# Routed experts: 43 tiles written out on TensorE, with the last expert's weights awaited at the nineteenth

## The diff under test

The number of routed tiles is computed and is 43 instead of 44, the largest number that 4608 pairs and eight experts can need. TensorE's loop over routed tiles is unrolled by the program that builds the kernel. The wait for the eighth expert's weights stands ahead of the nineteenth routed tile (tile 36) instead of the third (tile 20); the table's bound for the eighteen tiles ahead of it is the seventh expert. The load of that expert's gate and up weights begins when the shared expert's last gate and up product is done, and the load of its down weights when its last down product is. The other engines take the odd count over.

```diff
--- before.py
+++ after.py
@@ -70,7 +70,7 @@
 C13, C2 = W13 // STAGE, W2 // STAGE2
 CHUNKS_W = C13 + C2
 SHARED = EXPERTS - 1
-ROUTED_TILES = 44
+ROUTED_TILES = (2 * TILES * TILE + EXPERTS * (TILE - 1)) // TILE
 ROW = 2 * DIM + 4
 N144 = TILES * EXPERTS
 
@@ -709,6 +709,8 @@
                 for b in range(2):
                     sp.wait_ge(row_used, it * 2 + b + 1 + TILES)
                     load_row(it * 2 + 2 + b, b)
+            sp.wait_ge(row_used, ROUTED_TILES - 2 + TILES)
+            load_row(ROUTED_TILES - 1, 0)
 
 
         @block.gpsimd
@@ -850,10 +852,11 @@
                                             slot_rows[:, t, :], None).then_inc(scattered, 16)
                 pool.wait_ge(scattered, 16 * TILES * (k + 1))
 
-            pool.wait_ge(y_ps, TILES * UNITS)
-            for dst, rows, first, n in ((w13_all, 128, 0, 2 * W13), (w2_all, 128, 2 * W13, 2 * W2)):
+            for dst, first, n, used, count in ((w13_all, 0, 2 * W13, gu_ps, TILES * UNITS),
+                                               (w2_all, 2 * W13, 2 * W2, y_ps, TILES * UNITS)):
+                pool.wait_ge(used, count)
                 pool.dma_start(dst[:, SHARED * n:(SHARED + 1) * n],
-                               dram["parts"][SHARED, 0:rows, first:first + n]).then_inc(last_in, 16)
+                               dram["parts"][SHARED, :, first:first + n]).then_inc(last_in, 16)
 
             pool.wait_ge(y_read, TILES + 1)
             pool.dma_start(out[TOKENS - CHUNK:TOKENS, :].rearrange("(t p) d -> p t d", p=TILE),
@@ -868,7 +871,7 @@
                 pool.indirect_dma_start(out[:, :], bass.IndirectOffsetOnAxis(dest[:, m, 0:1], 0),
                                         orow[:, m % 2, :], None, compute_op=ALU.add).then_inc(y_stored[m % 2], 16)
             for b in range(2):
-                pool.wait_ge(y_stored[b], 16 * (ROUTED_TILES // 2))
+                pool.wait_ge(y_stored[b], 16 * ((ROUTED_TILES + 1 - b) // 2))
 
 
         @block.tensor
@@ -1220,29 +1223,24 @@
             pe.wait_ge(experts_in, 16 * 2 * SHARED)
 
             def expert_of(j):
-                return pe.value_load(tab[0:1, ds(j, 1)], min_val=0, max_val=EXPERTS - 1)
-
-            first = expert_of(1)
-            tile(TILES, 0, first, SHARED, lambda: turn_routed(1, 1))
-            tile(TILES + 1, 1, expert_of(2), first, lambda: turn_routed(0, 2))
-            pe.wait_ge(last_in, 32)
-            assert ROUTED_TILES % 4 == 0
-            with pe.Fori(0, ROUTED_TILES // 4 - 1) as it:
-                m = it * 4 + 2
-                e = [expert_of(m + 1)]
-                for i in range(4):
-                    tile(m + TILES + i, i % 2, e[i], e[i - 1] if i else lambda: expert_of(m),
-                         lambda: turn_routed(1 - i % 2, it * 2 + 2 + (i + 1) // 2),
-                         (lambda: e.append(expert_of(m + 2 + i))) if i < 3 else None)
-            n = TILES + ROUTED_TILES - 2
-            e0, e1 = expert_of(ROUTED_TILES - 1), expert_of(ROUTED_TILES)
-            tile(n, 0, e0, expert_of(ROUTED_TILES - 2), lambda: turn_routed(1, ROUTED_TILES // 2))
-            tile(n + 1, 1, e1, e0, None)
-            turn_hid(n + 1, 1)
-            down(n + 1, 0, e1)
-            turn_hid(n + 1, 2)
-            down(n + 1, 1, e1)
-            down(n + 1, 2, e1)
+                return pe.value_load(tab[0:1, 1 + j:2 + j], min_val=0,
+                                     max_val=SHARED - 1 if j < TILES else EXPERTS - 1)
+
+            e = [expert_of(0), expert_of(1)]
+            for j in range(ROUTED_TILES):
+                n, b = TILES + j, j % 2
+                if j == TILES:
+                    pe.wait_ge(last_in, 32)
+                more = j + 1 < ROUTED_TILES
+                tile(n, b, e[j], e[j - 1] if j else SHARED,
+                     (lambda: turn_routed((j + 1) % 2, (j + 1) // 2 + 1)) if more else None,
+                     (lambda: e.append(expert_of(j + 1))) if j and more else None)
+            n, last = TILES + ROUTED_TILES - 1, e[-1]
+            turn_hid(n, 1)
+            down(n, 0, last)
+            turn_hid(n, 2)
+            down(n, 1, last)
+            down(n, 2, last)
 
 
         @block.scalar
@@ -1442,14 +1440,14 @@
             turned(0, 0)
             tile(0, 0, first=True)
             tile(1, 1)
-            with act.Fori(1, (TILES + ROUTED_TILES) // 2 - 1) as it:
+            n = TILES + ROUTED_TILES - 1
+            assert n % 2 == 0
+            with act.Fori(1, n // 2) as it:
                 for b in range(2):
                     tile(it * 2 + b, b)
-            n = TILES + ROUTED_TILES - 2
-            tile(n, 0)
-            tile(n + 1, 1, more=False)
-            hid_copy(n + 1, 1)
-            hid_copy(n + 1, 2)
+            tile(n, 0, more=False)
+            hid_copy(n, 1)
+            hid_copy(n, 2)
 
 
         @block.vector
@@ -1866,7 +1864,9 @@
                 n = it * 2 + TILES
                 tile(n, lambda: finish(n - 1, 1, False, it - 1))
                 tile(n + 1, lambda: finish(n, 0, False, it))
-            finish(TILES + ROUTED_TILES - 1, 1, False, ROUTED_TILES // 2 - 1)
+            n = TILES + ROUTED_TILES - 1
+            tile(n, lambda: finish(n - 1, 1, False, ROUTED_TILES // 2 - 1))
+            finish(n, 0, False, ROUTED_TILES // 2)
 
 
 def kernel(**inputs):
```

## What the kernel has to compute

```python
def _L0_ffn_ref(x, input_ids, gate_w, gate_bias, w1, w2, w3, w1s, w2s, w3s):   # D = 192, I = 768, E = 8, K = 2
    def _expert(xf, W1, W2, W3):
        gate = jnp.minimum(xf @ W1, LIMIT)
        up = jnp.clip(xf @ W3, -LIMIT, LIMIT)
        return jax.nn.silu(gate) * up @ W2
    flat = x.reshape(-1, D)                                   # 2304 x 192
    scores = jnp.sqrt(jax.nn.softplus(flat @ gate_w))
    _, indices = jax.lax.top_k(scores + gate_bias, K)
    weights = jnp.take_along_axis(scores, indices, axis=1)
    weights = weights / jnp.clip(weights.sum(axis=-1, keepdims=True), 1e-06)
    combine = jnp.zeros((N, E)).at[jnp.arange(N)[:, None], indices].add(weights)
    y = _expert(flat, w1s, w2s, w3s)                          # the shared expert, all tokens
    ...                                                       # h: every expert on every token
    out_e = jnp.einsum('eti,eid->etd', h, w2)
    routed = jnp.einsum('etd,te->td', out_e, combine)
    return (y + routed).reshape(B, T, D)

h = _L0_tok_ref(x, ...)
h = h + _L0_attn_ref(_layernorm(h), ...)
h = h + _L0_ffn_ref(_layernorm(h), ...)
```

## Baseline

| | before |
|---|---|
| time, median of 3 runs | 933.55 us |
| the profiled execution: time / span | 938.66 / 936.9 us |
| TensorE matmul busy | 797.0 us (85%) |
| TensorE weight load busy | 486.7 us (52%) |
| VectorE busy | 682.9 us (73%) |
| ScalarE busy | 443.7 us (47%) |
| GpSimd busy | 416.9 us (44%) |
| gate and up matmuls (L1165), 930 | 234.3 us |
| down matmuls (L1184), 1116 | 128.0 us |
| TensorE's share of the chain that ended last | 70% |

### Profiler output for the unedited kernel

How to read it: one execution, slowest core, us unless ns; L and a number is a source line. 1 busy time by engine, 2 the same in 40 slices (tenths; PEclk the granted TensorE clock), 3 DMA queues, 4 the chain that set the end, 5 groups by cost and what they waited for, 6 DMA issues and landing times.

```text
span 936.9 us, 19981 instructions
## 1 busy us (share of the span) xinstructions
PE 797.0 (85%) x5702; PEld 486.7 (52%) x5703; DVE 682.9 (73%) x1473; ACT 443.7 (47%) x818; POOL 416.9 (44%) x468
## 2 busy tenths in 40 slices
PE   5999968679899787686887559999799999999994
PEld 5864423345577511111766536666566666666663
DVE  4677687833477587696576788989688888888884
ACT  1333356443233566777434425555355455455452
POOL 7589889940022788887002027600232223333332
PEclk9999987579999978798897579999999999999998
DMA  9634344410100144444505931230322222222211
GB/s 288 223 118 146 116 132 143 130 54 1 59 2 2 58 131 134 129 136 123 228 1 198 405 118 67 70 57 22 124 33 30 34 34 34 34 34 34 34 24 14
DMA packets 64830, 87.88 MB, mean 94 GB/s; under 512 B 12832, under 2 KB 51056, under 8 KB 63632
## 3 DMA queue, kind: packets, MB, share of 16 engines
q1 hardware_dynamic: 54016, 69.76, 23.1%
q0 software_dynamic: 9600, 14.93, 7.3%
q10 hardware_dynamic: 1168, 2.58, 1.0%
HBM read 53.74 MB, written 33.51 MB: 93 GB/s over the span
## 4 chain that ended last, share of the span: by engine, by line
PE 70%; DVE 15%; ACT 6%; issue 4%; DMA 2%; DVEq 0%; ACTq 0%; POOL 0%; POOLq 0%
PE psum L1165 21%; PE psum L1184 10%; PE psum L913 9%; PE psum L1174 4%; PE psum L496 3%; PE psum L507 2%; DVE arena_b L531 2%; PE psum L1109 2%; PE psum L883 2%; PE psum L1006 2%; PE psum L483 2%; PE psum L1053 1%; PE psum L1018 1%; PE psum L1146 1%; PE psum L394 1%
## 5 line engine op out<-in xcount | busy, mean ns | idle before, releaser
L1165 PE MATMUL psum<-arena,xT 128*128 (+1 forms) x930 | 234.3, 383 | 11.5 <-issue 6.5
L868 POOL DMA_INDIRECT out<-orow,dest x44 | 79.0, 1796 | 189.4 <-DVE orow L1847 178.4
L1425 ACT ACTIVATE arena_b<-psum 128x256 f32<-128x256 f32 x186 | 71.3, 383 | 183.0 <-PE psum L1165 158.8
L1833 DVE SCALAR_TENSOR_TENSOR arena_b<-arena_b 128x256 f16<-128x256 f32 x372 | 141.1, 421 | 14.2
L1165 PEld LDWEIGHTS psum<-arena,xT 128*128 128x128 f16 x930 | 86.8, 99 | 82.5 <-issue 15.9
L1184 PE MATMUL psum<-arena,hidT 128*128 (+1 forms) x1116 | 128.0, 248 | 0.9 <-ACT hidT L1430 0.9
L1430 ACT ACTIVATE hidT<-psum 128x512 f16<-128x512 f16 x186 | 110.8, 596 | 9.9 <-PE psum L1174 9.3
L1826 DVE TENSOR_SCALAR arena_b<-psum 128x256 f32<-128x256 f32 x186 | 78.8, 424 | 30.6 <-ACT arena_b L1425 28.0
L913 PE MATMUL psum<-arena 97*128 97x384 f32 (+1 forms) x288 | 99.8, 503 | 0.3 <-DVE arena_b L1599 0.3
L795 POOL TENSOR_TENSOR hidT<-stage,scale 128x512 f16<-128x512 f32 (+1 forms) x81 | 81.8, 1010 | 37.7 <-DMA stage<-in_w 32.8
L1184 PEld LDWEIGHTS psum<-arena,hidT 128*128 128x128 f16 x1116 | 90.6, 98 | 6.2 <-issue 1.3
(11 more groups left out here) (226 smaller groups left out, 1174.2 us busy)
## 6 DMA issues: line engine op xcount, KB each, us to landing
stage<-in_w SPq DMA_DIRECT2D x54, 256.0 KB, 2.9
arena<-parts SPq DMA_DIRECT2D x8, 1536.0 KB, 12.9
arena<-in_patches SPq DMA_DIRECT2D x18, 384.0 KB, 7.8
parts<-hidT SPq DMA_DIRECT2D x54, 128.0 KB, 2.4
parts<-stage SPq DMA_DIRECT2D x54, 128.0 KB, 2.5
stage<-in_w SPq DMA_DIRECT2D x27, 192.0 KB, 2.4
arena<-parts SPq DMA_DIRECT2D x8, 576.0 KB, 33.2
xrow<-slots SPq DMA_DIRECT2D x44, 96.0 KB, 1.9
```

What stands on the lines that cost most here:

```text
L868: pool.indirect_dma_start(out[:, :], bass.IndirectOffsetOnAxis(dest[:, m, 0:1], 0), orow[:, m % 2, :], None, compute_op=ALU.add).then_inc( ...
L1165: mm = pe.matmul(bank[u][:, :], xT16[:, b, k, :], w13_all[:, ds(e * 2 * W13 + w * W13 + h * 2 * HIDDEN + u * 512, 512)], start=(k, h, w) = ...
L1833: dve.scalar_tensor_tensor(out=dst, in0=sgate[:, u, :], scalar=SILU_LIMIT, in1=sup[:, u, :], op0=ALU.min, op1=ALU.mult).then_inc(hid_parts, 1)
```

## Timing with the edit

Run time went down by 2.8%.

| | before | after |
|---|---|---|
| time, median | 932.85 us (4 runs, 931.33 to 935.26) | 906.88 us (4 runs, 901.90 to 913.40) |
| ratio | | 0.9723, 95% interval 0.9658 to 0.9789 |
| profiled execution, time / span | 938.66 / 936.9 us | 907.12 / 905.3 us |
| tile 18 to tile 19 | 5.56 us | 5.57 us |
| tile 19 to tile 20 | 10.74 us | 5.56 us |

The kernel became 26.0 us faster. The interval of the ratio makes that 20 to 32 us, because single executions of one kernel lie far apart: 11.5 us in the four of the kernel after, and 13.5 us (925.87 to 939.34) in thirteen more of the kernel before. The two traces give more: the spans differ by 31.6 us, of which 2.5 us are from ahead of the change: tile 17 starts at 646.79 in the one and at 644.27 in the other, with nothing changed in TensorE's program before it.

The account below looks back on a forecast made before the run. TensorE was taken to bound the kernel where the change acts; about 6 us (wait), about 14 us (loop) and 5.68 us (dropped tile), 25.7 us in all, off 933.55 gave 908 us, range 901 to 915.

Parts of the forecast that it names:

- the wait for the last expert's weights: Ahead of tile 20: 5.02 us idle and a slow restart (group of five 2.16 us instead of 1.24) go, about 6 us.
- the dropped tile: One routed tile fewer on TensorE's path, claimed to be worth another 5.68 us.
- the loop's term: Routed loop: 24.08 us an iteration against 22.7 for four tiles of 5.68; 1.4 us a turn, about 14 us in ten.
- the pitch of 5.68 us: Routed tiles written out: each takes 5.68 us, like an iteration's second tile; 42 of them 238.6 us.
- The first tile of an iteration: Routed loop: the first tile takes 6.70 us against the second's 5.68, a loss of 1.02 us.
- the slow case: Written-out routed tiles: each of 42 loses 1.02 us, adding 43 us, 951 us in all; slower by over 0.5%: chance 0.04.
- Why the head costs: Head of each routed-loop turn: the expert number is read with nothing to hide it; 1.4 us a turn.
- The rival: Written-out routed tiles: TensorE can't be fed as fast as by a loop, 951 us; slower by over 0.5%: chance 0.04.

## Afterwards

### Why the prediction was right, and where a term was off

The change makes the kernel 26.0 us faster (932.85 to 906.88 us), where 25.7 us were predicted (908 us). The way and the parts held: the loop, the wait for the last expert's weights and the dropped tile all gave time back on TensorE's path. That the two numbers agree to 0.3 us is partly luck, since the measured one is only good to 20 to 32 us. By the traces, counted from tile 17 on, the gain is 29.1 us: the loop's term was too small by about 4 us, and two small costs that weren't foreseen, 1.5 us together, work against the change.

Between the start of tile 18 and the start of the last tile the kernel before took 264.15 us and the kernel after 233.52. The 30.6 us of difference are, by the distances between tiles: nine turns of the loop at 1.84 us, 16.6; the wait with the first turn behind it, 6.9; the dropped tile, 5.6; the first tile behind the loop, 1.6.

- **The main cause of the gain is the loop.** TensorE bounds this stage, and in the loop four tiles took 24.08 us where four plain ones take 22.24. Writing the routed tiles out, alone, took 17.9 us from the stage (920.8 us measured in full). The prediction had 14 us for it, ten turns at 1.4. A turn costs 1.84, and the prediction had no term for the loop's end: the first tile behind it, with two reads ahead of it, began 7.16 us behind the one before, 1.44 of them idle.
- **The step that failed is the pitch of 5.68 us.** The prediction took the second tile of an iteration as what every tile would take once written out, because the next expert's number has to be read in each. It measured 5.56 us in all of them: the read inside a tile is free there. In the loop without reads at its head the second tile takes 5.56 us too, so its 0.12 us more were a delay from the head that had not been made up. The third tile keeps most of its own (5.64 us, and 5.61 without the head's reads), which no run explains. Over 42 tiles the 0.12 us are 5 us. At 5.56 us the prediction had given 903 us.
- **The first tile of an iteration was misread, with little effect.** The prediction has 6.70 us for it, from the rows of the chain of waits; there the second tile's row begins 0.16 us late, and by the timeline it is 6.54 us. In the same way the stretch of 264.3 us is 264.15. So the first tile loses 0.86 us against the second and not 1.02, and the slow case of 42 such tiles would have been 36 us and not 43.
- **Why the head costs was only half right.** The prediction said that the expert's number is read there with nothing to hide it. Taking the reads and what hangs on them out of the loop's head brings an iteration to 22.29 us, so the jump itself is free. But the same two reads at every fourth tile of the program written out cost 0.23 us, not 1.4. Jump with reads costs 0.62 us an iteration, jump with address arithmetic 0.24, all three 1.84. It takes reads at the head of a loop with the next addresses computed from them. How they do it is not shown.
- **The wait was sized well.** About 6 us were predicted. Moved alone with the loop kept it gives 5.3 us, and in a program already written out it costs 6.7 us: 4.98 idle and the rest a restart at half the clock (granted clock 0.50 in the 2.4 us behind it, which is 1.2 of 2.4 GHz). By the Trainium skill, "TensorE: Matmul & The Clock Gate", section "The HAM clock gate", an idle array falls to 1.2 GHz; the trace agrees. The last expert's weights, loaded behind the running tiles, held up nothing: their load began at 649.9 us and tile 36, the first that waits for them, at 750.5. What made room for this is that the rows are sorted by expert. Every token goes to two different experts, so at least 2304 of the rows, eighteen tiles, are other experts', and the last expert's can't begin within them.
- **The dropped tile** gives one pitch, 5.56 us, as it was all on the path (5.68 predicted).
- **Not foreseen:** 0.55 us at tile 18, ahead of which two numbers are read in a row instead of one (that these are the reason was not tested), and 1.0 us at the end, where the addition of the second last tile took 5.12 us to land and the last one waits for it. Both are against the change. The second isn't bound to the change: from the start of the last tile's first product to the end it was 20.4 us before and 21.4 after, but 20.5 in the kernel with the same 43 tiles and reads at every fourth of them.
- **The rival** that a program written out can't be fed as fast as a loop (951 us) did not come true: 23 loads of 16 KB of code in 265 us instead of 5, and no idle time beside them.
- **Why the timed 26 and the 29 of the traces differ:** executions of one kernel differ by up to 13.5 us, and the start of tile 17, with nothing changed in TensorE's program ahead of it, lies anywhere from 643 to 653 us in eight traces. The interval of the ratio, 20 to 32 us, holds both.

### What to carry to other kernels

Where an engine that bounds a stage runs a loop, compare the pitch inside an iteration with the pitch of the same work written out, and count the tiles just behind the head as part of the head's price: here it was 1.84 us in 24, of which only 0.50 us was shown as idle time. Look at the loop's end too: with two reads behind it, it cost 1.6 us once. Without reads at the head an iteration of the loop was within 0.05 us of four tiles written out (22.29 against 22.24 us), so it should pay to read what the next iteration needs before its jump rather than behind it; no run here has that kernel. And a wait for data that only late work needs belongs right ahead of the first work that can need it: where it stops the engine it costs its idle time and a slow restart on top, here 6.7 us for 4.98 of idle time.

### What was not expected of the hardware

- The price of a loop's head is not the sum of its parts: 0.05 us an iteration for the jump, 0.24 with address arithmetic, 0.62 with reads, 1.84 with all, and 0.23 for reads and addresses without the jump. By the Trainium skill, "Advanced Engine Details and Errata", section "Control Flow Timing", a branch that always jumps takes about 51 ns and one that compares first about 108 ns. No row here shows a branch's own duration, and none of it held up TensorE: in the loop without reads at its head the tiles on both sides of the jump take 5.56 us, as tiles written out do, and the 0.05 us lie two tiles behind the head.
- The first tile behind the routed loop, with two reads ahead of it, began 1.6 us late, with 1.44 us of idle time, in all five kernels that have the loop, whatever stood at its head. The first tile behind the shared expert's loop, without reads, began on time (5.56 us).
- A read of a number into a TensorE register between two groups of products costs nothing measurable in a program written out: 5.56 us a tile with it and 5.56 us in the tiles under the shared expert, which have none.
- The Trainium skill, "DMA: Bandwidth & Descriptors", section "Latency and other measured facts", has a floor of about 600 ns for a `tensor_load`. No row here shows a read's own duration; if the expert's number is read at that floor, two reads are 1.2 us, an estimate from that page's figure. Two of them added 0.57 us to a loop's head when nothing hung on their values, and 0.23 us at a tile's head in the program written out, so by that estimate more than half of it stayed hidden.
- The stretch ahead of the routed tiles, the same in all eight kernels, ends up to 9.5 us apart (643.14 to 652.63 us), which is a third of what this change is worth.
